# Weight residues and bias additions of a two-layer gated cross-attention kernel: from GpSimd to VectorE

## The edit

The eight subtractions that make the low parts and the four bias additions are issued by VectorE, with the same operands and the same waits on other engines. They leave GpSimd's list and are put into VectorE's; a few neighbours in the lists of TensorE and VectorE change places. The core of the diff:

```diff
 "tensor":
-        scan.6.3 mlp_up.0.0 stack.1.3 scan.6.4 scan.6.5 shift.5 values.4 scan.6.6 mlp_down.0.0 join.0.0.1
+        scan.6.3 stack.1.3 mlp_up.0.0 scan.6.4 shift.5 values.4 scan.6.5 scan.6.6 mlp_down.0.0 join.0.0.1
...
 "vector":
+        bias.0.0 scan.2.2 scan.2.3 bias.0.1 scan.2.4 scan.2.5 share.0 scan.2.6 scan.2.7 scan.3.0 scan.3.1
...
+        normed.1.0.1 ffn_up.0.0.0 ffn_up.0.0.1 scan.7.2 split.0 scan.7.3 ffn_up.0.1.0 ffn_up.0.0.2 scan.7.4
...
+        normed.2.0.0 scan.7.7 ffn_down.0.1 shift.7 norm.2.0.1 normed.2.0.1 split.1 query.1.0.0 split.2 split.3 query.1.0.1
+        split.4 share.6 split.5 bias.2.0 share.7 scan.8.0 scan.8.1 scan.8.2 scan.8.3 scan.8.4 scan.8.5 scan.8.6
...
+        clamp.14.2 up.0 clamp.15.0 up.1 split.6 clamp.15.1 up.2 split.7 clamp.15.2 up.3 bias.2.1 share.14 up.4
...
 "gpsimd":
-        norm.0.0.0 norm.0.0.1 norm.0.1.0 norm.0.1.1 bias.0.0 bias.0.1 norm.1.0.0 norm.1.0.1 split.0 stack.1.3
-        norm.2.0.0 norm.2.0.1 split.1 split.2 split.3 split.4 split.5 bias.2.0 norm.1.1.0 norm.1.1.1 norm.2.1.0
-        norm.2.1.1 norm.3.0.0 norm.3.0.1 weigh.0 split.6 weigh.1 split.7 bias.2.1 weigh.2 weigh.3 weigh.4
+        norm.0.0.0 norm.0.0.1 norm.0.1.0 norm.0.1.1 norm.1.0.0 norm.1.0.1 stack.1.3 norm.2.0.0 norm.2.0.1
+        norm.1.1.0 norm.1.1.1 norm.2.1.0 norm.2.1.1 norm.3.0.0 norm.3.0.1 weigh.0 weigh.1 weigh.2 weigh.3
...
-                if step[0] == "bias":
-                    _, i, b = step
-                    pool.wait_ge(*before)
-                    pool.wait_ge(xn_done, QH * (both(normed_no, "normed", i, b) + 1))
-                    pool.wait_ge(bias_scaled, 1)
-                    xb = x[:, b * QT:(b + 1) * QT, :]
-                    nc.gpsimd.tensor_tensor(xb, xb, bias_out[:, i // 2:i // 2 + 1, :].broadcast_to([128, QT, D]),
-                                            ALU.add).then_inc(biased, 1)
-                    before = (biased, bias_no[step] + 1)
...
-                if step[0] == "split":
-                    n = step[1]
-                    w, cols = n % 2, slice(n // 2 * CHUNK, (n // 2 + 1) * CHUNK)
-                    pool.wait_ge(*before)
-                    pool.wait_ge(split_hi, n + 1)
-                    nc.gpsimd.tensor_tensor(w_lo[w][:, cols], w_raw[w][:, cols],
-                                            w_hi[w][:, cols].bitcast(F32), ALU.subtract).then_inc(split_lo, 1)
-                    before = (split_lo, n + 1)
...
+                elif kind == "bias":
+                    _, i, b = step
+                    dve.wait_ge(xn_done, QH * (both(normed_no, "normed", i, b) + 1))
+                    dve.wait_ge(bias_scaled, 1)
+                    xb = x[:, b * QT:(b + 1) * QT, :]
+                    nc.vector.tensor_tensor(xb, xb, bias_out[:, i // 2:i // 2 + 1, :].broadcast_to([128, QT, D]),
+                                            ALU.add).then_inc(biased, 1)
+                elif kind == "split":
+                    n = step[1]
+                    w, cols = n % 2, slice(n // 2 * CHUNK, (n // 2 + 1) * CHUNK)
+                    dve.wait_ge(split_hi, n + 1)
+                    nc.vector.tensor_tensor(w_lo[w][:, cols], w_raw[w][:, cols],
+                                            w_hi[w][:, cols].bitcast(F32), ALU.subtract).then_inc(split_lo, 1)
```

More of the change, by code:

```diff
@@ L97 @@
         up.6 clamp.15.2 out_proj.1.0 join.1.1.1 up.7 out_proj.1.1 down.0 down.1 norm.3.1.0 weigh.4 norm.3.1.1
-        weigh.5 normed.3.1.0 normed.3.1.1 up.8 turn.3.1.0 weigh.6 down.2 down.3 turn.3.1.1 down.4 weigh.7
-        route.1 down.5 weigh.8 down.6 up.9 down.7 comb.1 up.10 up.11 up.12 up.13 up.14 down.8 up.15 down.9 up.16
+        normed.3.1.0 weigh.5 normed.3.1.1 up.8 turn.3.1.0 weigh.6 down.2 down.3 turn.3.1.1 down.4 weigh.7
+        route.1 down.5 weigh.8 down.6 up.9 down.7 comb.1 up.10 up.11 up.12 up.13 up.14 down.8 up.15 up.16 down.9
         up.17 up.18 down.10 up.19 down.11 down.12 up.20 weigh.9 up.21 down.13 down.14 down.15 down.16 up.22
         down.17 down.18 down.19 down.20 up.23 down.21 down.22 up.24 up.25 up.26 up.27 weigh.10 up.28 down.23
-        up.29 up.30 down.24 up.31 up.32 weigh.11 down.25 down.26 up.33 weigh.12 weigh.13 down.27 down.28 down.29
+        up.29 up.30 up.31 down.24 up.32 weigh.11 down.25 down.26 up.33 weigh.12 weigh.13 down.27 down.28 down.29
         down.30 weigh.14 up.34 up.35 up.36 up.37 weigh.15 weigh.16 up.38 down.31 weigh.17 down.32 up.39 up.40
-        weigh.18 weigh.19 down.33 down.34 weigh.20 down.35 weigh.21 up.41 down.36 down.37 weigh.22 weigh.23
+        weigh.18 weigh.19 down.33 weigh.20 down.34 down.35 weigh.21 up.41 down.36 down.37 weigh.22 weigh.23
         up.42 up.43 down.38 weigh.24 down.39 down.40 down.41 down.42 weigh.25 down.43 weigh.26 weigh.27 weigh.28
@@ L110 @@
     "vector": """
-        turn.0.0.0 norm.0.0.0 norm.0.0.1 normed.0.0.0 keys.0 normed.0.0.1 query.0.0.0 v_ones norm.0.1.0
-        query.0.0.1 turn.0.0.1 norm.0.1.1 normed.0.1.0 stack.0.0 normed.0.1.1 scan.0.0 scan.0.1 query.0.1.0
+        turn.0.0.0 norm.0.0.0 norm.0.0.1 normed.0.0.0 keys.0 normed.0.0.1 query.0.0.0 v_ones query.0.0.1
+        norm.0.1.0 turn.0.0.1 norm.0.1.1 normed.0.1.0 stack.0.0 normed.0.1.1 scan.0.0 scan.0.1 query.0.1.0
         scan.0.2 scan.0.3 scan.0.4 scan.0.5 query.0.1.1 turn.0.1.0 turn.0.1.1 scan.0.6 scan.0.7 shift.0 scan.1.0
@@ new lines @@
+        shift.2 scan.3.2 scan.3.3 stack.1.0 scan.3.4 stack.1.1 scan.3.5 scan.3.6 share.1 scan.3.7 scan.4.0
+        shift.3 stack.1.2 scan.4.1 scan.4.2 scan.4.3 scan.4.4 scan.4.5 scan.4.6 scan.4.7 scan.5.0 shift.4
+        share.2 scan.5.1 stack.1.3 scan.5.2 scan.5.3 scan.5.4 scan.5.5 share.3 scan.5.6 scan.5.7 scan.6.0
+        scan.6.1 shift.5 scan.6.2 scan.6.3 ffn_w scan.6.4 scan.6.5 mlp_down.0.0 norm.1.0.0 scan.6.6 scan.6.7
+        normed.1.0.0 share.4 scan.7.0 mlp_down.0.1 norm.1.0.1 shift.6 turn.1.0.0 turn.1.0.1 scan.7.1
@@ new lines @@
+        normed.1.0.1 ffn_up.0.0.0 ffn_up.0.0.1 scan.7.2 split.0 scan.7.3 ffn_up.0.1.0 ffn_up.0.0.2 scan.7.4
+        scan.7.5 ffn_up.0.1.1 turn.2.0.0 ffn_down.0.0 scan.7.6 norm.2.0.0 ffn_up.0.1.2 share.5 normed.2.0.0
+        scan.7.7 ffn_down.0.1 shift.7 norm.2.0.1 normed.2.0.1 split.1 query.1.0.0 split.2 split.3 query.1.0.1
+        split.4 share.6 split.5 bias.2.0 share.7 scan.8.0 scan.8.1 scan.8.2 scan.8.3 scan.8.4 scan.8.5 scan.8.6
+        scan.8.7 shift.8 mlp_down.1.0 norm.1.1.0 scan.9.0 scan.9.1 turn.2.0.1 mlp_down.1.1 normed.1.1.0
@@ new lines @@
+        norm.1.1.1 scan.9.2 scan.9.3 turn.1.1.0 normed.1.1.1 ffn_up.1.0.0 ffn_up.1.0.1 scan.9.4 scan.9.5
+        clamp.8.0 ffn_up.1.1.0 ffn_up.1.0.2 scan.9.6 clamp.8.1 scan.9.7 clamp.8.2 ffn_up.1.1.1 shift.9
+        turn.1.1.1 ffn_down.1.0 norm.2.1.0 scan.10.0 ffn_up.1.1.2 scan.10.1 scan.10.2 normed.2.1.0 ffn_down.1.1
+        scan.10.3 norm.2.1.1 turn.2.1.0 scan.10.4 clamp.9.0 scan.10.5 scan.10.6 normed.2.1.1 scan.10.7 clamp.9.1
+        clamp.9.2 scan.11.0 query.1.1.0 share.8 scan.11.1 scan.11.2 shift.10 scan.11.3 query.1.1.1 scan.11.4
@@ new lines @@
+        scan.11.5 scan.11.6 scan.11.7 shift.11 share.9 clamp.10.0 scan.12.0 turn.2.1.1 clamp.10.1 scan.12.1
+        clamp.10.2 scan.12.2 scan.12.3 scan.12.4 clamp.11.0 scan.12.5 scan.12.6 scan.12.7 scan.13.0 clamp.11.1
+        clamp.11.2 shift.12 share.10 scan.13.1 scan.13.2 scan.13.3 scan.13.4 scan.13.5 scan.13.6 share.11
+        scan.13.7 shift.13 clamp.12.0 scan.14.0 scan.14.1 clamp.12.1 clamp.12.2 out_proj.0.0 scan.14.2 scan.14.3
+        norm.3.0.0 out_proj.0.1 norm.3.0.1 scan.14.4 scan.14.5 normed.3.0.0 scan.14.6 scan.14.7 normed.3.0.1
@@ L138 @@
+        turn.3.0.0 clamp.13.0 clamp.13.1 turn.3.0.1 shift.14 clamp.13.2 share.12 route.0 scan.15.0 scan.15.1
+        scan.15.2 scan.15.3 scan.15.4 scan.15.5 clamp.14.0 scan.15.6 scan.15.7 shift.15 share.13 clamp.14.1
+        clamp.14.2 up.0 clamp.15.0 up.1 split.6 clamp.15.1 up.2 split.7 clamp.15.2 up.3 bias.2.1 share.14 up.4
         share.15 up.5 out_proj.1.0 norm.3.1.0 up.6 out_proj.1.1 norm.3.1.1 normed.3.1.0 up.7 turn.3.1.0
@@ L166 @@
     "gpsimd": """
-        norm.0.0.0 norm.0.0.1 norm.0.1.0 norm.0.1.1 bias.0.0 bias.0.1 norm.1.0.0 norm.1.0.1 split.0 stack.1.3
-        norm.2.0.0 norm.2.0.1 split.1 split.2 split.3 split.4 split.5 bias.2.0 norm.1.1.0 norm.1.1.1 norm.2.1.0
-        norm.2.1.1 norm.3.0.0 norm.3.0.1 weigh.0 split.6 weigh.1 split.7 bias.2.1 weigh.2 weigh.3 weigh.4
[L170 to L173, removed]
+        norm.0.0.0 norm.0.0.1 norm.0.1.0 norm.0.1.1 norm.1.0.0 norm.1.0.1 stack.1.3 norm.2.0.0 norm.2.0.1
+        norm.1.1.0 norm.1.1.1 norm.2.1.0 norm.2.1.1 norm.3.0.0 norm.3.0.1 weigh.0 weigh.1 weigh.2 weigh.3
+        weigh.4 weigh.5 norm.3.1.0 weigh.6 norm.3.1.1 weigh.7 weigh.8 weigh.9 weigh.10 weigh.11 weigh.12
+        weigh.13 weigh.14 weigh.15 weigh.16 weigh.17 weigh.18 weigh.19 weigh.20 weigh.21 weigh.22 weigh.23
+        weigh.24 weigh.25 weigh.26 weigh.27 weigh.28 weigh.29 weigh.30 weigh.31 weigh.32 weigh.33 weigh.34
```

(1 more changed line is left out.)

## What the kernel has to compute

```python
x = x + tanh(g_xattn[0]) * L0_xattn(layernorm(x), ctx)   # 16 heads, softmax, relu(out @ W1 + b1) @ W2 + b2
x = x + tanh(g_ffn[0])   * L0_ffn(layernorm(x))          # silu(gate) * up, integer weights / 127, hidden 384
x = x + tanh(g_xattn[1]) * L1_xattn(layernorm(x), ctx)   # 16 heads, clip, softmax, @ Wo + bo
x = x + tanh(g_ffn[1])   * L1_ffn(layernorm(x))
def L1_ffn(x):                                           # E = 8 experts, F = 344, K = 2
    topk_w, topk_idx = top_k(x @ Ws + bs, K)
    combine = sum(one_hot(topk_idx, E) * softmax(topk_w)[..., None], axis=1)
    h = silu(einsum('td,edf->tef', x, Wg)) * einsum('td,edf->tef', x, Wu)
    return einsum('ted,te->td', einsum('tef,efd->ted', h, Wd), combine)
```

## The kernel as it stood

| | before |
|---|---|
| median of 3 runs | 285.39 us |
| the profiled execution | 285.78 us |
| its span in the trace | 284.0 us |
| TensorE busy | 253.1 us (89%) |
| VectorE busy | 207.8 us (73%) |
| ScalarE busy | 129.0 us (45%) |
| GpSimd busy | 115.4 us (41%) |

### Profiler output for the unedited kernel

One profiled execution on the slowest core, in us unless ns is written; L12 is line 12 of the kernel. 1 busy time (PEld: TensorE's weight loads), 2 busy tenths in 40 slices (PEclk: granted clock), 3 DMA queues, 4 the chain that ended last, 5 costly groups with the idle time before them and its releaser, 6 DMA issues.

```text
span 284.0 us, 4238 instructions
## 1 busy us (share of the span) xinstructions
PE 253.1 (89%) x1372; PEld 181.8 (64%) x1372; DVE 207.8 (73%) x543; ACT 129.0 (45%) x267; POOL 115.4 (41%) x107
## 2 busy tenths in 40 slices
PE   1579978999996889999996998898999999999995
PEld 0246534667663567555554365587788998898985
DVE  4886689967876589999998488786977338838551
ACT  2456876756676635547563354321432204304120
POOL 6610300002639420200020017981599826986960
PEclk9999999999999999999997599999999999999999
DMA  5765930023002900022000040110011110111000
GB/s 147 111 114 146 216 131 0 0 60 145 1 2 55 259 1 0 3 63 49 2 0 2 1 150 0 35 41 0 20 60 57 57 37 20 56 61 50 2 1 37
DMA packets 10570, 15.58 MB, mean 55 GB/s; under 512 B 2211, under 2 KB 7717, under 8 KB 10165
## 3 DMA queue, kind: packets, MB, share of 16 engines
q1 hardware_dynamic: 9600, 14.92, 18.9%
q10 hardware_dynamic: 948, 0.40, 0.5%
HBM read 10.63 MB, written 0.56 MB: 39 GB/s over the span
## 4 chain that ended last, share of the span: by engine, by line
PE 56%; DVE 7%; issue 3%; ACT 3%; POOL 0%; DVEq 0%; POOLq 0%
PE ps L929 51%; PE ps L1038 1%; ACT ex L631 1%; PE ps L995 1%; DVE xn L782 1%; DVE mx L805 1%; DVE ex L825 1%; PE ps L960 1%; DVE xn L899 1%; PE ps L1048 1%; DVE x L846 1%; PE ps L1117 0%; DVE o_tok L899 0%; ACT xn L704 0%; ACT pv L637 0%
## 5 line engine op out<-in xcount | busy, mean ns | idle before, releaser
L547 POOL TENSOR_TENSOR e_h<-e_h,q_st 128x512 f32<-128x512 f32 (+3 forms) x55 | 71.2, 1294 | 49.3 <-DVE e_h L912 44.0
L805 DVE TENSOR_REDUCE mx<-ps 128x2 f32<-128x308 f32 x128 | 56.3, 471 | 13.0 <-PE ps L929 11.6
L631 ACT ACTIVATE ex<-ps 128x512 f32<-128x512 f32 x80 | 45.4, 599 | 15.7 <-PE ps L929 14.9
L929 PE MATMUL ps<-k_st,q_st 128*128 128x308 f32 x128 | 48.9, 418 | 4.0 <-DVE mx L805 3.0
L929 PEld LDWEIGHTS ps<-e_down,e_h 128*128 128x128 f32 x352 | 42.2, 192 | 1.4
L929 PE MATMUL ps<-e_down,e_h 128*128 128x128 f32 x352 | 42.6, 275 | 0.0
L499 POOL TENSOR_SCALAR rstd<-mv 128x2 f32<-128x2 f32 x16 | 3.5, 218 | 90.5 <-DVE mv L773 89.9
L929 PEld LDWEIGHTS ps<-k_st,q_st 128*128 128x128 f32 x128 | 25.3, 204 | 23.0 <-DVE mx L805 12.0
L929 PE MATMUL ps<-qk_hi,w_hi 128*128 128x512 f32 x88 | 37.1, 422 | 1.5 <-DVE o_tok L899 1.1
L929 PE MATMUL ps<-q_st,k_st 128*128 128x512 f32 x80 | 34.4, 452 | 2.5 <-ACT q_st L624 1.6
L929 PE MATMUL ps<-qk_lo,w_hi 128*128 128x512 f32 x88 | 34.8, 396 | 0.0
(11 more groups left out here) (108 smaller groups left out, 376.5 us busy)
## 6 DMA issues: line engine op xcount, KB each, us to landing
q_st<-comb_rows SPq DMA_DIRECT2D x16, 256.0 KB, 3.1
w_raw<-in_experts SPq DMA_DIRECT2D x2, 1408.0 KB, 6.4
q_st<-qk_hi SPq DMA_DIRECT2D x16, 128.0 KB, 3.3
e_down<-in_experts SPq DMA_DIRECT2D x1, 1408.0 KB, 6.3
q_st<-qk_lo SPq DMA_DIRECT2D x8, 128.0 KB, 3.3
q_st<-q_st SPq DMA_DIRECT2D x6, 160.0 KB, 3.9
w_raw<-in_f_int SPq DMA_DIRECT2D x1, 576.0 KB, 3.7
x<-in_x SPq DMA_DIRECT2D x4, 128.0 KB, 4.0
```

Source lines behind the costliest of these rows:

```text
L547: ins = nc.gpsimd.tensor_tensor(h, h, comb_row[first:end, m % ROW_SLOTS, :], ALU.mult)
L631: nc.scalar.activation(ex[:, u % 2, t, :], ps[:, E_BANK[n % 2], :], ACT.Exp).then_inc(e_read, 1)
L805: nc.vector.tensor_reduce(mx[:, u % 2, k // 2, 2 * (k % 2):2 * (k % 2) + 2], ps[:, A_BANK[n % 2], 0:2 * S].rearrange("p (h s) -> p h s", h=2),
L929: return nc.tensor.matmul(o, lhsT, rhs, start=start, stop=stop, skip_group_check=True)
```

## Timing with the edit

Run time went up by 1.3%.

The kernel after takes 288.39 us (median of four runs, 287.57 to 289.60) against 285.27 us before; the ratio is 1.0128, interval 1.0065 to 1.0191. It is slower, by 1.9 us at the lower end of the interval. The forecast was 283.2 us. A ratio leaves out runs that lay over 1.5% above the fastest of their kernel, and a median doesn't, so the two need not agree.

What follows compares the result with a forecast made beforehand. TensorE was taken to bound the kernel over long stretches, but to wait around the change for a chain of engines including VectorE. The sum was 285.4 - 1.3 - 0.9 = 283.2 us, range 281.3 to 285.3.

Steps and rivals of the forecast that it cites:

- The change removes this: Moving subtractions and bias additions off GpSimd ends its blocking of VectorE: stalls of 2.97 us at 85 us, 1.5 at 171.
- The stall that was to go at 85 us: At 85 us VectorE's pair writing xn loses 2.97 us of stall, of which TensorE can use 1.3 us.
- The stretch from 171 to 178 us: Clamp stalls of 1.5 and 0.9 us go, 2.6 us of work is added, GpSimd's weighing comes sooner: 0.9 us gained.
- The work on VectorE: Eight subtractions and four bias additions add 10.4 us to VectorE, mostly where it idles or waits for TensorE.
- the named way to a slower kernel: The 10.4 us delay maxima and clamps TensorE needs; a third on the path, gains halved: about 287.5 us; chance of slower 0.14.

## Afterwards

### Why the prediction was wrong

The forecast was 283.2 us, faster; the kernel took 288.39 us against 285.27 us before, slower by a factor of 1.0128 (1.0065 to 1.0191).

**The main cause.** Taking the first subtraction out of GpSimd's list let a fill behind it (a MEMSET of 3.51 us, of rows of the second layer's queries) start sooner, onto the two TENSOR_SCALAR of VectorE that write the normalised rows for TensorE. These took 3.68 us together in place of 0.60, and the stretch of TensorE's work around them 12.27 us in place of 9.37: a loss of 2.90 us, the largest of all. With the fill alone held back until the first subtraction was done, and all moved work still on VectorE, the stretch took 9.36 us and the kernel 285.68 us, as much as the kernel before (285.63 us). With the two instructions alone issued in another form, SCALAR_TENSOR_TENSOR, the fill stayed in place, they took 0.62 us and the stretch 9.37 us. With the fill alone put early in the kernel before, they took 3.68 us there too, and runs at a mean granted clock of 0.982 took 287.42 to 287.86 us against 284.80 to 285.76.

**The step that failed** is "The change removes this": the prediction saw that GpSimd's work blocks VectorE, and counted only the blocks that would go away. It did not ask what GpSimd would do with the time, so its sum has no term for the 2.90 us. The meeting is no accident of the schedule: VectorE's pair waits for a result of GpSimd, the inverse root of the variances, and the fill now stands right behind that root in GpSimd's list, so they start together (69.89 and 69.91 us).

**The stall that was to go at 85 us,** of two such TENSOR_SCALAR beside five subtractions on GpSimd. Rightly read and sized: 1.3 us was forecast, and the stretch became 1.47 us shorter (19.94 to 18.47), as the pair there took 0.60 us in place of 3.56. These subtractions were not given back alone; three further kernels that have them on VectorE took 18.51 us there.

**The stretch from 171 to 178 us.** Forecast: 0.9 us gained, as two clamps of VectorE would lose their stalls beside subtractions on GpSimd. Measured: 0.77 us lost up to the second batch's first output projection, 0.36 us won back by the second batch's routing, so 0.41 us lost. One stall did go (2.20 to 0.69 us). The other stayed (1.47 and 1.50 us), and a clamp between them that had run free took 1.77 us in place of 0.69. The step held that the clamps are stalled by the subtractions alone, but the weighing of the experts' tiles on GpSimd stalls them as well: a subtraction of 0.88 us ahead of the clamp put it behind the start of the weighing. With the last two subtractions and the last bias addition given back to GpSimd, and the fill held, the clamp took 0.69 us and the stretch 22.97 us, as before (22.94).

**The work on VectorE.** Forecast: harmless, and the way to a slower kernel if it delayed what TensorE waits for, with about 287.5 us (by its own terms, a third of 10.4 us on the path and the gains halved, 287.8). The work was 8 x 0.88 + 4 x 0.69 = 9.8 us. With the fill held and all of it on VectorE the kernel took as long as before, gain and loss of the two places above included. So the named way to a slower kernel came true only in the delayed clamp, within the 0.41 us; the kernel was slower mainly through the fill.

**What stays open.** In place of -1.3 and -0.9 us the three places gave -1.47, +0.41 and +2.90 us, +1.84 us in all. The medians of the two kernels differ by 3.1 us; the rest stands in runs that were not traced, and its cause is not shown.

The Trainium skill, page "SBUF — State Buffer", section "Who interferes with whom", says that VectorE's `tensor_scalar` can go into a mode in which it competes with GpSimd for a shared pair of ports, and that an instruction of VectorE with two inputs in SBUF competes with GpSimd instructions that read SBUF, not with those that only write it. The traces agree as far as they go: TENSOR_SCALAR took 3.68 us beside a fill, the form with two SBUF inputs 0.62 us beside the same fill. The Trainium skill, page "SBUF — State Buffer", section "SBUF: two separate sides", says that whoever starts first has the ports for the whole instruction; the trace shows VectorE's pair starting 0.02 us before the fill, and the fill taking 3.51 us, as long as where it ran apart from the pair, so by the trace's starts the later one won. Here the order of starts did not tell which of the two waits.

### What to carry to other kernels

When work leaves an engine's list, look at what stands behind it: the next instruction starts sooner, and the question is what it then meets. Where one result of GpSimd released both a TENSOR_SCALAR of VectorE and the next long instruction of GpSimd, a pair of these took 3.56 us (beside five subtractions, in the kernel before) and 3.68 us (beside the fill, in two kernels) in place of 0.60. A wait on a later event, or another form of VectorE's instruction, took that away beside the fill (2.9 us); the other form was not tried beside an instruction of GpSimd that reads. Judge a move between GpSimd and VectorE by stretches between landmarks of the trace, one by one: here +2.90, -1.47 and +0.41 us stood behind one number.

### What was not expected of the hardware

Runs of one and the same kernel differed by 4 us and more along with their mean granted TensorE clock: the kernel with the held fill took 282.10 and 282.49 us at a mean of 0.994 and 285.49 to 286.19 us at 0.976, and the kernel before 283.39 us at 0.988 and 289.07 us at 0.963. With the fill put early in the kernel before, one run shows the granted clock at 0.50 (the lower level, 1.2 GHz) from 75 to 77 us, right behind 2.79 us in which TensorE had been idle, and eight products that took 1.05 us in the kernel after took 1.90 us there; in the kernel after, an idle time of 2.80 us left the clock at 1.00. What decides between the two stays open.
